# A cross-attention and mixture-of-experts block on eight cores: stacks of 98 rows with maxima opposite rows of ones, and a rebuilt opening

## The chip, the cores and the metric

One Trainium2 chip, all 8 cores; every core works on its own two of the 16 batch elements and none talks to another. The metric is the device time of the slowest core in microseconds.

## The reference, cut to what matters

```python
def reference(x, ctx, ...):                        # x, ctx: (16, 256, 256) fp32
    n = layernorm(x)
    h = mha(n, n, n, Wq1, bq1, ..., causal=True)    # 16 heads of 16
    a = mha(h, ctx, ctx, Wq2, bq2, ..., causal=False)
    x = x + a
    n = layernorm(x)
    s = n @ W_gate + b_gate                          # 8 experts
    w = top-2 of s, the others 0                      # the raw scores are the weights
    return x + sum_e w[:, e] * (relu(n @ W1[e] + b1[e]) @ W2[e] + b2[e])

def mha(xq, xk, xv, ...):
    q, k, v = projections with bias
    w = softmax(q @ k.T / 4)                          # fp32
    return (w @ v) @ Wo + bo
```

## The kernel before, in words

**Precision.** TensorE multiplies in a rounded fp32 (fp32r), so every operand is split in a high part (rounded, written by ScalarE) and a low part (the rest, by VectorE or GpSimd). A product is high x high + high x low + low x high. `product` (L809) has 12 matmuls for a 256x256 result, `half_product` (L817) six.

**Stacks.** Head size is 16, so the parts of a head's product are stacked along the contraction. A key stack `stack_k` has for each head 64 rows: 16 elements times 4 blocks, which are key high, key high, key low and a fourth block of -1. Two heads of a pair (parity 0 and 1) share the 128 rows, the other parity's rows being zero. A query stack `stack_q` has opposite them query high, low, high, and a fourth block that holds zeros and in one row per parity the row maxima. One matmul (L972) then gives the scores of a head. When the row maxima are known, the same stacks multiplied the other way round (L985) give the transposed scores less the maxima, and ScalarE takes the exponent (L500). Projections are evacuated into `staging_q` and `staging_k` (L578, L733) and DMAs on SP's queue bring them into the stacks (L346 keys: six of 128 KB a unit; L362 queries).

**Units and ticks.** There are four units of 16 heads: layer 1 for batch 0 and 1, layer 2 for batch 0 and 1. A hand-set table orders TensorE: at tick `S_START[m] + i` the score of a head, at `T_START[m] + i` its shifted product, at `VALUES_AT` the products with the values, and at `JOBS_AT` everything else, by name: `xt` (transpose of the normalised x), `q1 k1 v1 q2 k2 v2`, `fold` and `foldb` (the first output projection folded into the second query's), `mt` (maxima transposed), `hd`, `ot` (heads' output normalised and transposed), `wo`, `ht`, `gate`, `gt`, `wt`, `bw`, `w1`, `w2`. The other engines walk the same ticks in order. A job in `LATE` is evacuated one tick later. Weight splits (numbered by pair of weights; high on ScalarE, low on GpSimd if in `POOL_SPLITS`, else on VectorE) and loads have tables too. `WARM_UP` and `WARM_AFTER` are fillers, matmuls on zeros (L799) without a result that is used.

**Maxima.** VectorE takes a row maximum of each head's scores (L640 and L643 in layer 1 with the causal mask, L636 in layer 2); after eight heads `mt` transposes them, ScalarE copies them out of PSUM (L541) and sends 8 KB on its own queue into the stack (L507). The shifted product of those heads waits for that.

**The opening.** SP loads x of batch 0, biases, constants, two query and key weights in one DMA, x of batch 1, values' weights, rows, `fold`'s weights, the context and the gate, in this order. GpSimd (`set_blocks`, `set_minus`) zeroes each stack half and sets its 64 rows to -1 and takes the inverse root of the variance (L406) in between. VectorE makes the statistics (L612, L617, L619) and the normalisation (L624).

## Time and profile before

| | |
|---|---|
| three runs | 174.76, 175.79, 173.78 us; median 174.76 |
| profiled execution | 175.21 us; span of its slowest core 173.5 |
| TensorE, matmul / weight load busy | 158.2 / 136.9 us |
| VectorE, ScalarE, GpSimd busy | 110.0, 92.6, 75.0 us |
| chain that ended last | PE 79%, DVE 9%, DMA 5% |

The page gives busy time of each engine (PE is TensorE, DVE VectorE, ACT ScalarE, POOL GpSimd, SP the engine that issues most DMAs; a "q" after a name is its sequencer). Its picture of the span in 40 slices, in tenths of a slice:

```profile
PE   6999189998897999998599999999999999999991
DVE  0588944678989983899157977530575664743343
PEclk9999957999999999999569999999999999999999
DMA  4898425898545455789236000000000000010001
```

PEclk is the clock that TensorE was granted, 9 for full speed (2.4 GHz), 5 for half of it.

### The profile page before, as it was taken

What the parts mean: (1) busy time and instruction counts of PE and PEld (TensorE: products, weight loads), DVE (VectorE), ACT (ScalarE), POOL (GpSimd) and SP (SyncE); (2) the same over time, 40 slices, a digit from 0 to 9 for tenths busy, and PEclk for the clock granted to TensorE, in tenths of its full rate; (3) what the DMA queues carried; (4) which work ended last, traced back from release to release, by engine and by line L of the source; (5) the groups of instructions that cost most, each with busy time, mean ns of one, the idle gap of its engine ahead of it and who ended that gap; (6) DMA issues with size and microseconds to landing.
All of it is one profiled execution on the core that took longest, in us unless ns stands there. A gap on an engine that the chain in (4) does not pass through costs nothing.

```text
span 173.5 us, 3475 instructions; the slowest of 8 cores (168.6 to 173.5 us)
## 1 busy us (share of the span) xinstructions
PE 158.2 (91%) x1248; PEld 136.9 (79%) x1248; DVE 110.0 (63%) x323; ACT 92.6 (53%) x184; POOL 75.0 (43%) x89
## 2 busy tenths in 40 slices
PE   6999189998897999998599999999999999999991
PEld 5788188987575788875596868688999999999991
DVE  0588944678989983899157977530575664743343
ACT  2035034281786789854276868579453445544530
POOL 8554980259689796632200000102522423463320
PEclk9999957999999999999569999999999999999999
DMA  4898425898545455789236000000000000010001
GB/s 108 233 260 256 138 64 84 216 262 204 146 127 128 141 149 137 164 143 297 70 79 158 10 2 4 2 2 4 0 0 0 4 2 4 7 53 4 0 0 60
DMA packets 15708, 16.15 MB, mean 93 GB/s; under 512 B 1515, under 2 KB 14539, under 8 KB 15691
## 3 DMA queue, kind: packets, MB, share of 16 engines
q1 hardware_dynamic: 15611, 15.86, 36.0%
q8 instruction: 10, 0.16, 0.4%
q14 instruction: 7, 0.06, 0.1%
q10 hardware_dynamic: 80, 0.07, 0.1%
HBM read 7.98 MB, written 0.52 MB: 49 GB/s over the span
## 4 chain that ended last, share of the span: by engine, by line
PE 79%; DVE 9%; DMA 5%; ACT 2%; POOL 1%; issue 1%; ACTq 1%; DVEq 0%; POOLq 0%; SPq 0%
PE g_bank L809 21%; PE s_bank L809 10%; PE s_bank L972 10%; PE o_bank L799 9%; PE t_bank L985 9%; PE o_bank L1006 8%; PE g_bank L817 6%; DMA stack_q<-mrow 3%; DVE res L624 3%; DMA stack_q<-staging_q 2%; PE g_bank L927 2%; PE g_bank L952 1%; PE g_bank L933 1%; DVE w_down L607 1%; DVE s_bank L643 1%
## 5 line engine op out<-in xcount | busy, mean ns | idle before, releaser
L500 ACT ACTIVATE prob<-t_bank 128x384 f32<-128x384 f32 (+1 forms) x64 | 32.9, 543 | 10.7 <-PE t_bank L985 9.3
L972 PE MATMUL s_bank<-stack_k,stack_q 128*128 128x256 f32 x128 | 29.3, 314 | 2.4 <-DVE mx L643 1.2
L985 PE MATMUL t_bank<-stack_q,stack_k 128*128 128x256 f32 x128 | 26.6, 298 | 2.7 <-DMA stack_q<-mrow 2.7
L972 PEld LDWEIGHTS s_bank<-stack_k,stack_q 128*128 128x128 f32 x128 | 19.9, 193 | 8.4 <-issue 6.3
L985 PEld LDWEIGHTS t_bank<-stack_q,stack_k 128*128 128x128 f32 x128 | 19.9, 196 | 5.0 <-DMA stack_q<-mrow 3.1
L477 POOL TENSOR_TENSOR staging_q<-raw_own,staging_q 128x512 fp32r<-128x512 f32 x10 | 12.9, 1291 | 22.6 <-ACT staging_q L561 22.5
L636 DVE TENSOR_REDUCE mx<-s_bank 128x2 f32<-128x512 f32 x32 | 20.7, 685 | 2.3 <-PE s_bank L972 1.8
L799 PE MATMUL o_bank<-staging_q 128*128 128x512 f32 x60 | 17.8, 451 | 1.4 <-POOL staging_q L410 1.4
L809 PE MATMUL g_bank<-act_t,w_up 128*128 128x256 f32 x132 | 17.5, 283 | 0.0
L809 PEld LDWEIGHTS g_bank<-act_t,w_up 128*128 128x128 f32 x132 | 16.3, 188 | 0.7 <-issue 0.4
L406 POOL TENSOR_TENSOR rstd<-rstd,cst 128x2 f32<-128x2 f32 x4 | 3.1, 772 | 31.1 <-DVE rstd L619 29.3
L799 PEld LDWEIGHTS o_bank<-staging_q 128*128 128x128 f32 x60 | 12.9, 224 | 4.1 <-POOL staging_q L410 1.4
L817 PE MATMUL g_bank<-act_t,w_att 128*128 128x256 f32 x72 | 11.7, 310 | 4.3 <-DVE w_down L733 4.2
L1006 PE MATMUL o_bank<-prob,val 128*32 128x256 f32 (+1 forms) x256 | 15.4, 358 | 0.0
L472 POOL TENSOR_SCALAR_AFFINE_SELECT prob<-prob 128x256 f32<-128x256 f32 x32 | 13.7, 446 | 3.6 <-ACT prob L500 3.3
L643 DVE CUSTOM_DVE_ANT_0 s_bank<-s_bank,cst 128x256 f32<-128x256 f32 x32 | 14.9, 464 | 0.0
L817 PEld LDWEIGHTS g_bank<-act_t,w_att 128*128 128x128 f32 x72 | 10.4, 212 | 5.0 <-DVE w_down L733 4.4
L726 DVE SCALAR_TENSOR_TENSOR sums<-g_bank,wexp,sums 128x256 f32<-128x256 f32 x20 | 8.8, 479 | 8.1 <-PE g_bank L809 7.9
L578 ACT ACTIVATE staging_q<-g_bank,bias 128x512 fp32r<-128x512 f32 x8 | 5.4, 689 | 11.9 <-PE g_bank L817 8.4
L809 PE MATMUL g_bank<-w_down,staging_q 128*128 128x256 f32 x84 | 11.2, 282 | 0.0
L477 POOL TENSOR_TENSOR o_t<-x_in,o_t 128x512 fp32r<-128x512 f32 x5 | 6.4, 1285 | 10.2 <-ACT o_t L561 10.2
L640 DVE CUSTOM_DVE_ANT_0 s_bank<-s_bank,cst 128x128 f32<-128x128 f32 x32 | 9.7, 304 | 1.8 <-PE s_bank L972 1.6
(146 smaller groups left out, 297.8 us busy)
## 6 DMA issues: line engine op xcount, KB each, us to landing
stack_k<-w_down SPq DMA_DIRECT2D x24, 128.0 KB, 4.1
stack_q<-staging_q SPq DMA_DIRECT2D x8, 256.0 KB, 4.7
sums<-in_w SPq DMA_DIRECT2D x4, 512.0 KB, 5.3
raw_own<-in_w SPq DMA_DIRECT2D x4, 512.0 KB, 4.8
stack_q<-staging_q SPq DMA_DIRECT2D x16, 128.0 KB, 2.7
prob<-in_watt SPq DMA_DIRECT2D x3, 512.0 KB, 7.7
x_in<-in_x SPq DMA_DIRECT2D x2, 256.0 KB, 5.2
prob<-in_ctxT SPq DMA_DIRECT2D x1, 512.0 KB, 10.9
```

What stands on the lines that cost most here:

```text
L472: nc.gpsimd.affine_select(out=diagonal, in_=diagonal, compare_op=ALU.is_ge, fill=0.0, base=0, pattern=[[0, 2], [1, P]], channel_multiplier ...
L477: nc.gpsimd.tensor_tensor(hid[number % HIDDEN][:, LO], relu[number % HIDDEN][:], hid[number % HIDDEN][:, HI], ALU.subtract).then_inc(hid_l ...
L500: nc.scalar.activation(prob[:, h % HALF, low:], t_bank[n % 2][:, low:], ACT.Exp, scale=HD ** -0.5) \
L636: nc.vector.tensor_reduce(mx[q][:, :, col:col + 1], s[:, :].rearrange("p (c k) -> p c k", c=2), AX.X, ALU.max).then_inc(max_done, 1)
L640: nc.vector.tensor_tensor_reduce(out=s[:, 0:P], in0=s[:, 0:P], in1=cst[:, CAUSAL + P:CAUSAL + 2 * P], scale=1.0, scalar=-3e38, op0=ALU.add ...
L643: nc.vector.tensor_tensor_reduce(out=s[:, S:2 * S], in0=s[:, S:2 * S], in1=cst[:, CAUSAL:CAUSAL + 2 * P], scale=1.0, scalar=-3e38, op0=ALU ...
L799: nc.tensor.matmul(o_bank[:], zeros[:, 0:P], zeros, start=True, stop=True)
L809: last = nc.tensor.matmul(g[:, o * D:(o + 1) * D], still[:, a, c, o * P:(o + 1) * P], moving[:, b, c, :], start=(c == 0 and a == b), stop= ...
L817: last = nc.tensor.matmul(g[:, 0:S], weights[:, a, c, o * P:(o + 1) * P], data[:, b, c, :], start=(c == 0 and a == b), stop=(c == C2 - 1 a ...
L972: return nc.tensor.matmul(s_bank[g % 2][:, c * S:(c + 1) * S], stack_q[q][:, at(h), c * P:(c + 1) * P], stack_k[q][:, at(h), h % 2, :], st ...
L985: return nc.tensor.matmul(t_bank[n % 2][:, col:col + S], stack_k[u % B][:, at(h), h % 2, c * P:(c + 1) * P], stack_q[u % B][:, at(h), :], ...
L1006: last = nc.tensor.matmul(o_bank[32 * i:32 * i + 32, lo:base + S], val[q][:, c, h, :], src, start=(c == 0), stop=(c == 1), skip_group_chec ...
```

## The change

- The fourth block is gone. A stack has 98 rows: 48 for each parity and then two, `MAX_ROW` on. There the query stack holds the maxima with their sign turned (ScalarE's copy out of PSUM has scale -1) and the key stack ones in the half of its parity. Scores and shifted products read rows 0 to 97. The query stack's two rows are cleared by a small DMA before each unit (`clear_row`), the ones laid once (`first_ones`).
- Key transfers are eight per unit, one for each pair and parity (96 KB; two halves of one head for the first pair of unit 0), and TensorE waits for each pair. Query transfers have 48 of 64 rows' data, 768 KB a unit; unit 0's first four are issued by ScalarE. The keys' column order is now made in the split (`key_columns`), and their biases are loaded again in that order (`bias_k`).
- Opening: the identity, then key and query weights one by one, ahead of biases, x of batch 1 and the other constants. `fold`'s weights, the context and one row are loaded from ScalarE's queue at ticks 0 to 5. The normalisation is a scalar_tensor_tensor; each batch has its own statistics. GpSimd zeroes three stack halves and VectorE the fourth. `half_product` begins with the data's high part. Ahead of the first transpose there are 20 fillers, four after it, 18 more at four ticks.
- `JOBS_AT`, `VALUES_AT`, `SPLITS_AT`, `POOL_SPLITS`, `LOADS_AT`, `LATE` and `T_START[0]` are new throughout.

```diff
-ROWS = BLOCKS * HD
+ROWS = (BLOCKS - 1) * HD
+MAX_ROW, STACK = 2 * ROWS, 2 * ROWS + 2
...
-T_START = (13, 22, 30, 41, 58, 66, 75, 84)
-WARM_UP = 34
-WARM_AFTER = {-19: 6, 3: 4, 4: 8, 5: 5, 6: 3}
+T_START = (12, 22, 30, 41, 58, 66, 75, 84)
+SPLIT_PAIRS = 1
+WARM_UP, KEEP_WARM = 20, 4
...
-    -19: [("xt", 0)], -5: [("k1", 0)], -4: [("k1", 1), ("foldb", 0), ("v1", 0)], -3: [("q1", 0), ("q1", 1)],
-    -2: [("xt", 1), ("fold", 0), ("k1", 2)], -1: [("k1", 3)], 1: [("q1", 2)], 2: [("q1", 3)], 3: [("v1", 1)],
-    9: [("mt", 0)], 10: [("k2", 0)], 11: [("k2", 1)], 17: [("mt", 1)], 25: [("mt", 2)], 27: [("hd", 0)],
+    -10: [("xt", 0)], -8: [("k1", 0), ("q1", 0)], -7: [("k1", 1)], -6: [("q1", 1)], -5: [("xt", 1)], 1: [("v1", 0)],
+    4: [("k1", 2), ("k1", 3)], 6: [("q1", 2), ("v1", 1)], 8: [("fold", 0), ("mt", 0), ("q1", 3)], 9: [("foldb", 0)],
+    10: [("k2", 0)], 17: [("mt", 1)], 25: [("mt", 2)], 27: [("hd", 0)], 28: [("k2", 1)], 32: [("hd", 1), ("ot", 0)],
...
-EARLY_SPLITS = 2
-POOL_SPLITS = {3, 5, 6, 7, 8, 9, 10, 13, 15, 17, 18, 19}
+EARLY_SPLITS = (1, 0)
+POOL_SPLITS = {3, 6, 9, 10, 13, 15, 17, 19, 20}
...
-    -6: [2], 0: [3], 8: [4, 5, 6], 12: [7], 15: [8], 18: [9], 20: [10], 21: [11], 27: [12], 29: [13], 32: [14],
-    34: [15], 38: [16, 17], 54: [18], 56: [19], 59: [20], 67: [21],
+    -6: [2], 4: [3], 8: [4], 12: [5], 13: [6], 14: [7], 20: [8], 21: [9, 10], 23: [11], 29: [12], 30: [13],
+    31: [14], 38: [15, 16, 17], 57: [18], 59: [19, 20], 79: [21],
 }
-LOADS_AT = {-2: [3], 12: [4], 17: [5], 21: [6], 25: [7], 35: [8], 38: [9], 54: [10]}
...
-KEYS_FILL = (35, 56)
+LOADS_AT = {3: [2], 8: [3], 28: [4, 5], 32: [6], 33: [7], 34: [8], 37: [9], 44: [10]}
...
+FIRST_QUERIES = {-7: 0, -6: 1, -5: 2, -3: 3}
+LN1_STATS, LN1_NORM, REST_AT = -9, -6, 9
+ROW_LOAD, FOLD_LOAD, CTX_LOAD, KEYS2_LOAD = 0, 3, 5, -10
+WARM_AT = {-7: 2, -6: 3, 1: 8, 4: 5}
+KEYS_FILL = (34, 56)
...
+        def queries_fill(engine, u, p, halves):
+
+            q = u % B
+            engine.wait_ge(read["q1" if u < B else "q2"], 2 * q + halves.stop)
+            if u >= B:
+                engine.wait_ge(st_done, H * (q + 1))
+            engine.dma_start(stack_q[q][0:MAX_ROW, 2 * p + halves.start:2 * p + halves.stop, :].bitcast(F32),
+                             staging_q[2 * HD * p:2 * HD * (p + 1), 0:OFFSET, halves, :].bitcast(F32)) \
+                .then_inc(filled_q[halves.start][p], DMA_INC)
...
-                for r in range(OFFSET):
-                    if r == 0:
-                        sp.wait_ge(high[name], 2 * (q + 1))
-                    elif r == K_LOW:
-                        sp.wait_ge(read[name], 2 * (q + 1))
-                    for c in range(2):
-                        sp.dma_start(stack_k[q][ROWS * c + r:ROWS * (c + 1):BLOCKS, :, c, :].bitcast(F32),
-                                     staging_k[ROWS * c:ROWS * (c + 1), r].bitcast(F32)).then_inc(filled_k, DMA_INC)
+                for c in range(2):
+                    sp.dma_start(stack_k[q][ROWS * c:ROWS * (c + 1), c, 2 * p + halves.start:2 * p + halves.stop, :].bitcast(F32),
+                                 staging_k[2 * HD * p + HD * c:2 * HD * p + HD * (c + 1), 0:OFFSET, halves, :].bitcast(F32)) \
+                        .then_inc(filled_k[halves.start][p], DMA_INC)
...
             load_x(0)
-            sp.dma_start(bias[:], bcol).then_inc(const_in, DMA_INC)
-            sp.dma_start(cst[:], const).then_inc(const_in, DMA_INC)
-            load_weights(0)
+            sp.dma_start(cst[:, IDENT:IDENT + P], const[:, IDENT:IDENT + P]).then_inc(ident_in, DMA_INC)
+            for n in EARLY_SPLITS:
+                load_first(n)
+            sp.dma_start(bias[:], bcol).then_inc(bias_in, DMA_INC)
+            sp.dma_start(bias_k[:], bcol[:, BK1:BK2 + 2].rearrange("(e h) n -> h e n", h=PAIRS)).then_inc(bias_k_in, DMA_INC)
             load_x(1)
...
+            clear_row(0)
+            first_ones(0)
+            for p in range(SPLIT_PAIRS):
+                fill_keys(0, p, slice(0, 1))
+            for p in range(SPLIT_PAIRS, PAIRS):
+                fill_keys(0, p, slice(0, 2))
+            for p in range(SPLIT_PAIRS):
+                fill_keys(0, p, slice(1, 2))
+                fill_queries(0, p, slice(1, 2))
+            clear_row(1)
+            first_ones(1)
...
             set_blocks()
-            set_minus(0, 0)
-            pool.wait_ge(const_in, 2 * DMA_INC)
+            nc.gpsimd.memset(power[:], -0.5).then_inc(power_set, 1)
+            set_zero(0, 0)
+            nc.gpsimd.memset(staging_k[:, OFFSET].bitcast(F32), 1.0).then_inc(blocks_set, 1)
+            nc.gpsimd.memset(val[0][:], 1.0).then_inc(val_set[0], 1)
+            pool.wait_ge(power_set, 1)
             root(ln1, 0)
-            set_minus(0, 1)
+            pool.wait_ge(ln1[0], LN_STEPS)
+            nc.gpsimd.memset(val[1][:], 1.0).then_inc(val_set[1], 1)
             root(ln1, 1)
...
                 for t in range(2):
-                    nc.vector.tensor_scalar(dst[:, t, :], src[:, t, :], mv[:, t, 0:1], rstd[:, t:t + 1],
-                                            ALU.subtract, ALU.mult).then_inc(counter, 1)
+                    nc.vector.scalar_tensor_tensor(out=dst[:, t, :], in0=src[:, t, :], scalar=mv[q][:, t, 0:1],
+                                                   in1=rstd[q][:, t:t + 1].to_broadcast([P, D]), op0=ALU.subtract,
+                                                   op1=ALU.mult).then_inc(counter[q], 1)
...
+            nc.vector.memset(stack_k[0][:, 1].bitcast(F32), 0.0).then_inc(half_zero, 1)
             dve.wait_ge(x_loaded[0], DMA_INC)
...
-                return nc.tensor.matmul(s_bank[g % 2][:, c * S:(c + 1) * S], stack_q[q][:, at(h), c * P:(c + 1) * P],
-                                        stack_k[q][:, at(h), h % 2, :], start=True, stop=True)
+                return nc.tensor.matmul(s_bank[g % 2][:, c * S:(c + 1) * S],
+                                        stack_q[q][0:STACK, at(h), c * P:(c + 1) * P],
+                                        stack_k[q][0:STACK, h % 2, at(h), :], start=True, stop=True)
```

## Rows read from the trace of the kernel before

**Rows 1.** Spans and granted clock of the cores.
```profile
core 1: 173.5 us, clock 0.961
core 2: 168.6 us, clock 0.995
```

**Rows 2.** Core 1 by stage: from:to, length, busy microseconds (count), clock, DMA share, GB/s.
```profile
core 1: us, PE busy (x) PEld busy (x) DVE busy (x) ACT busy (x) POOL busy (x), PEclk, DMA share, GB/s
0.00:30.50 30.50, 24.53 (x112) 20.96 (x113) 17.85 (x28) 8.44 (x13) 18.55 (x17) 0.89 0.64 163
...
44.56:64.00 19.44, 17.90 (x161) 13.79 (x162) 18.37 (x92) 15.00 (x34) 16.93 (x28) 1.00 0.48 134
...
78.50:90.00 11.50, 8.68 (x46) 7.40 (x45) 6.87 (x13) 5.05 (x11) 2.55 (x2) 0.70 0.52 140
```

**Rows 3.** Chain of waits, opening: start, length, what.
```profile
1.38 10.84 PE o_bank L799 x34
...
17.25 4.63 DVE res L624 x2
...
26.57 3.80 DMA stack_q<-staging_q
...
30.50 0.71 PE s_bank L972 x4
```

**Rows 4.** VectorE's timeline, opening: start, length, line, operation, idle before.
```profile
4.31 0.75 DVE L612 BATCH_NORM_STATS2 stats<-x_in 128x6 f32<-128x256 f32 x2 [4.31 <-DMA x_in<-in_x]
...
7.44 3.77 DVE L624 TENSOR_SCALAR res<-x_in,mv,rstd 128x256 f32<-128x256 f32 x2 [1.89 <-POOL rstd L406]
```

**Rows 5.** Groups by line and shape: busy us, mean ns of one, idle before.
```profile
L624 DVE TENSOR_SCALAR x_in<-res,mv,rstd 128x256 f32<-128x256 f32 x4 | 1.5, 410 | 1.0 <-POOL rstd L406 1.0
...
L733 DVE SCALAR_TENSOR_TENSOR w_down<-g_bank,bias,w_down 128x256 fp32r<-128x256 f32 x8 | 3.8, 481 | 2.4 <-ACT w_down L578 2.2
...
L414 POOL MEMSET stack_k<- 128x2048 f32 x4 | 7.3, 1817 | 0.1
```

**Rows 6.** Chain of waits around 79 us.
```profile
79.35 5.12 DMA stack_q<-mrow
```

**Rows 7.** SP's DMA issues around 75 us.
```profile
73.99 0.52 SPq L316 DMA_DIRECT2D sums<-in_w  x1
...
75.64 4.69 SPq L346 DMA_DIRECT2D stack_k<-w_down  x6
```

**Rows 8.** TensorE's timeline at 84 us.
```profile
84.51 0.80 PE L985 MATMUL t_bank<-stack_q,stack_k 128*128 128x256 f32 x2 [2.28 <-DMA stack_q<-mrow]
```

**Rows 9.** ScalarE's timeline at 85 us.
```profile
85.19 0.63 ACT L489 ACTIVATE w_down<-sums 128x512 fp32r<-128x512 f32 x1 [3.73 <-DMA stack_k<-w_down]
```

**Rows 10.** Chain of waits: four fillers, and twelve matmuls of 256 columns.
```profile
34.73 0.93 PE o_bank L799 x4
...
89.78 1.40 PE g_bank L809 x12
```

**Rows 11.** Query and key transfers: issue ns min/median/max; landing of queries.
```profile
L362 SPq DMA_DIRECT2D stack_q<-staging_q x24: 542/597/1675, 26.6 to 93.4; - x24
...
DMA to landing us min/median/max: 2.6/2.9/5.4
```

**Rows 12.** Low splits on VectorE, one line: ns min/median/max, first and last start.
```profile
L607 DVE TENSOR_TENSOR w_up<-raw_own,w_up x3: 680/686/693, 59.1 to 88.9; 128x512 fp32r<-128x512 f32 x3
...
L607 DVE TENSOR_TENSOR w_down<-sums,w_down x1: 1766/1766/1766, 52.7 to 52.7; 128x512 fp32r<-128x512 f32 x1
```

**Rows 13.** Chain of waits: pairs of matmuls with 128 rows, after values, and with 24.
```profile
61.76 0.24 PE t_bank L985 x2
...
92.63 0.45 PE s_bank L972 x2
...
135.54 0.43 PE s_bank L946 x2
```

**Rows 14.** TensorE's weight loads, timeline.
```profile
135.47 0.29 PEld L946 LDWEIGHTS s_bank<-b_stack,wexp_stack 24*128 24x128 f32 x2
```

More of the change, by code:

```diff
@@ new lines, in _ @@
+            clear_row(0)
[9 more added lines that the diff above has]
+            first_ones(1)
+            for tick in TICKS:
+                if tick == KEYS2_LOAD:
+                    load_first(3)
+                if tick == REST_AT:
+                    sp.dma_start(rows[:, 1:3], brow[1:3].partition_broadcast(P)).then_inc(rows_in, DMA_INC)
+                    load_gate()
+                for _, name, number in jobs_at(tick - 1):
+                    if (name, number) == ("k1", 3):
+                        for p in range(PAIRS):
+                            fill_keys(1, p, slice(0, 2))
+                    elif (name, number) == ("q1", 3):
+                        for p in range(PAIRS):
+                            fill_queries(1, p, slice(0, 2))
+                    elif name == "q2":
+                        for p in range(PAIRS):
+                            fill_queries(unit("B", number // 2), p, slice(number % 2, number % 2 + 1))
@@ L391, in _ @@
                 for q in range(B):
                     if KEYS_FILL[q] == tick:
-                        fill_keys(unit("B", q))
+                        clear_row(unit("B", q))
+                        for p in range(PAIRS):
+                            fill_keys(unit("B", q), p, slice(0, 2))
                 if B2_REST == tick:
@@ L568, in evacuate @@
                     if name in ("q1", "q2"):
-                        if u and (f == 0 or u - 1 not in BOTH_HALVES):
+                        if u and (f == 0 or u > B):
                             queries_stacked(act, u - 1, f)
+                        if u == 1 and f == 0:
+                            for p in range(SPLIT_PAIRS):
+                                queries_wait(act, 0, 1, p)
                         if name == "q2" and number == 0:
@@ L594, in _ @@
                     weight_high(n)
+                if tick in FIRST_QUERIES:
+                    p = FIRST_QUERIES[tick]
+                    queries_fill(act, 0, p, query_fills(0, p)[0])
+                if tick == ROW_LOAD:
+                    act.dma_start(rows[:, 0], brow[0].partition_broadcast(P)).then_inc(row_in, DMA_INC)
+                if tick == FOLD_LOAD:
+                    load_fold()
+                if tick == CTX_LOAD:
+                    load_ctx()
                 for q in range(B):
@@ L812, in product, with half_product @@
                 return last
-            def half_product(g, weights, data, o):
-                for c in range(C2):
-                    for a, b in ((HI, HI), (HI, LO), (LO, HI)):
+            def half_product(g, weights, data, o, rest_ready=None):
+                for a, b in ((HI, HI), (LO, HI), (HI, LO)):
+                    if b == LO and rest_ready is not None:
+                        pe.wait_ge(*rest_ready)
+                    for c in range(C2):
                         last = nc.tensor.matmul(g[:, 0:S], weights[:, a, c, o * P:(o + 1) * P], data[:, b, c, :],
-                                                start=(c == 0 and a == b), stop=(c == C2 - 1 and a == LO))
+                                                start=(c == 0 and a == b), stop=(c == C2 - 1 and b == LO))
                 return last
@@ L854, in job @@
                         weights_split(pe, weight("att", w))
-                    if number % 2 == 0:
-                        pe.wait_ge(read["xt"], number // 2 + 1)
-                    last = half_product(g, w_att[:, ATT_PLACE[w]], act_t[number // 2], number % 2)
+                    pe.wait_ge(high["xt"], number // 2 + 1)
+                    last = half_product(g, w_att[:, ATT_PLACE[w]], act_t[number // 2], number % 2,
+                                        (read["xt"], number // 2 + 1))
                 elif name == "v1":
```

274 lines of the change are left out of this document (163 added, 111 removed), and 31 rows, old and new, of tables (JOBS_AT, LATE).

## The prediction, made before the change was run

> **What bounds the kernel now.** I read the cores first: the slowest takes 173.5 us, the quickest 168.6 [rows 1]. The stages of core 1 come next [rows 2]. From 107 us on TensorE is full and VectorE half busy: the feed-forward part, which the change only reorders. From 44.56 to 64 TensorE (17.90 of 19.44) and VectorE (18.37) are both full. Two stages have room: the 30.50 us until the first score (24.53 busy, but 40 of those matmuls are fillers on zeros), and 78.5 to 90 (8.68 busy of 11.5, granted clock 0.70).
>
> The chain of waits shows what sets the opening [rows 3]: 34 fillers to 12.2, the transposes, a normalisation of the *second* batch that takes 4.63 us, query and key products, then 3.80 us for the stacks' transfer. Two normalising instructions should take 0.41 us each [rows 5]; the pairs at 7.44 and 17.25 take 3.77 and 4.63 [rows 3, 4] while GpSimd runs memsets of 1.8 us [rows 5]. VectorE stood behind GpSimd, TensorE stood behind VectorE for 4 us, and then the clock fell: a mean of 0.89 over 30.50 us is 6.7 us at its lower level, 1.2 GHz.
>
> In the second stage the first shifted product of layer two waits until 84.51, 2.28 us idle [rows 8], for eight rows of maxima sent at 79.35. These 8 KB take 5.12 us [rows 6], because weight loads (73.99) and the last unit's keys (75.64) are ahead of them [rows 7]. A mean clock of 0.70 over 11.5 us is 6.9 us at the lower level. Core 2, at a mean clock of 0.995, did not fall here.
>
> **The opening, step by step.** Times are of core 1.
> - x lands at 4.31, its statistics end at 5.55 [rows 4]. The square root, 0.69 us, no longer waits for the constants: 6.3. The normalisation becomes a scalar_tensor_tensor, a form that takes 0.48 us on 128x256 [rows 5]: 7.3 instead of 11.2. The new memset on VectorE is in no row; at best it costs nothing, at worst the 1.8 us of GpSimd's of that size [rows 5], which also ends before x lands.
> - Fillers ahead of the transposes go from 34 to 20. The last were fast, 0.93 us for four [rows 10], so 14 fewer take 3.2 us off 12.2: transposes at 9.0, the high half of act_t at 10.1.
> - The key and query weights now stand behind 320 KB, not 466, and are loaded one by one. They were usable at 12.4 and are wanted at 10.1. I take them as just in time; late, they cost up to 2.3. The key biases in 16-byte pieces are issued near 3 us and have seven to land.
> - k1(0), q1(0) and k1(1), six matmuls each at 12 in 1.40 us [rows 10], end at 12.2. ScalarE's high and VectorE's low copies (0.69 and 0.48) leave the first query half ready near 12.8. Its transfer takes 2.6 at least [rows 11] and took 3.80 in the old opening [rows 3]; with 3.4 the **first score starts at 16.2** instead of 30.50. The six key transfers of the other pairs cost SP 0.6 us each [rows 11], their queries go out from ScalarE; the last land near 20, and eight fillers with the 12 matmuls of v1(0) cover TensorE until then. Clearing the maxima's rows and laying the ones is ahead of all this on SP and done by 8.
>
> That is 14.3 us, but work was moved behind the first score.
>
> **First score to first shifted product.** Before: 14.06 us. After, TensorE has 12 scores (2.9 us at 0.24 each), v1 twice (2.8), k1 and q1 of the second batch (2.8), k2(0) (0.7), fold and foldb (2.9), maxima (0.3), 13 fillers (3.0): 15.4 us. VectorE's 11 maxima and copies stay under that. The 8 KB of maxima may stand behind the second batch's keys: 0.4. So this point comes at 32.0, 12.6 earlier; k2(1) (0.7) and one score (0.24) are now behind it: **11.6 gained**, ends 8 and 13.
>
> **Ticks 12 to 33.** Low splits 5, 7, 8 and 18 go from GpSimd to VectorE, 20 the other way; two fall in this stage, where VectorE is full, one just ahead. One costs 0.69 us alone and took 1.77 at 52.7, when GpSimd was at its own splits [rows 12]: 1.4 to 3.5 for two. GpSimd is relieved, so I take the near end: **1.5 lost**. By the Trainium skill (SBUF — State Buffer, "SBUF: two separate sides") a VectorE instruction with two SBUF inputs and a GpSimd instruction that reads SBUF exclude each other for their whole length, and the 1.77 beside 0.69 agrees. By it all three moved splits would meet a block, 5.3 us instead of 1.5.
>
> **Around 79 us.** Load 9 moves from tick 38 to 37 and load 10 from 54 to 44, so 0.5 MB less is ahead of the maxima. ScalarE's split that waited 3.73 us for the last keys [rows 9] moves from tick 56 to 59, behind the first exponents. The stage costs core 1 2.8 us idle and half of the 4.4 busy microseconds at half clock: 5.0. The last keys still start only when the first layer's shifted products are done, so part stays: **3.5 gained**, ends 0 and 5.0.
>
> **What costs nothing.** 98 rows instead of 128: a pair with 24 rows takes 0.43 us, one with 128 takes 0.24 [rows 13], so fewer rows shorten none. Keys go in 32 transfers rather than 24; 4.8 us more of SP's time, hidden where SP waits for results. Four query transfers and three loads hold ScalarE's queue some 5 us, in the opening, where it is busy 8 of 30 us; without that cover they delay the query copies. The minus-one memsets leave GpSimd. A second wait per pair of scores is the sequencer's, behind a running matmul. The tail is reordered under a full TensorE: 0, plus or minus 1.
>
> **Sum.** 11.6 - 1.5 + 3.5 = 13.6 off the profiled 175.21 us (span 173.5, 1.7 around it): 161.6. That execution lies 0.45 above the median of 174.76, so **161.3 us**. Cores like core 2 gain 10.1 and under 1 more, to 158: the slowest stays one with the stall.
>
> **Rivals.**
> 1. *Gain given back on VectorE and in the queues.* The stall stays (+3.5) or the splits block (three at 1.77 for 1.5, +3.8): 165 to 168.6, 167 taken. For it: VectorE at 18.37 of 19.44, and 8 KB that took 5.12. Against: more DMA time before that point. 0.22.
> 2. *Slower: a change of row count empties the array.* Going from 128 to 24 rows, the pair costs 0.43, not 0.24 [rows 13], and its weight load starts at 135.47, when the matmuls before it are ending [rows 14], not under them: 0.19 a switch. The chain goes between scores or shifted products and 128-row or value work 67 times from 44.5 to 118 us and about 20 times before. 87 x 0.19 = 16.5: 177.8. Above 0.16 a switch the kernel is slower than before. Against: switches from the 32-column values pay already (0.45 [rows 13]), and 98 rows may count as full height; no row shows a height between 24 and 128. 0.07. By the Trainium skill (TensorE: Matmul & The Clock Gate, "The mechanism") the array is addressed in strips of 32 rows; 98 rows take all four, as 128 do.
> 3. *The opening's gain is eaten whole.* Late weights and a low clock through ticks 0 to 11: 13 us of work at half speed add 13, 174.3. For it: the clock fell after TensorE stood in the old opening; against: 24 fillers and packed products. 0.03.
> 4. *Better.* The first score at 14.5, the stall gone whole, the splits hidden: 161.3 - 1.7 - 1.5 - 1.1 = 157. 0.08.
>
> The forecast has 0.60 and its own range is 158.5 to 164.5.
>
> **Chances and range.** 1% (1.7 us) is what this measurement tells from none. Faster is the forecast with rivals 1 and 4: 0.90; slower is most of rival 2: 0.06; same is the rest of 2 and rival 3: 0.04. The range runs from rival 4's 157 to rival 1's end, 169, and leaves out rivals 2 and 3 and the tails.
>
> **What would show it.** First score near 16 and first shifted product near 32; a normalising pair near 1 us; pairs at 98 rows next to 128-row work at 0.24 (0.43 is rival 2); no stretch at the lower clock between the fillers and the first layer's end; TensorE's wait for the maxima at tick 58 under 1.5 us; VectorE's low splits at 0.7, not 1.8, in ticks 12 to 33. I am wrong if the first score comes after 20, if from it to the first shifted product are over 18, or if the 129 us from there to the end do not shorten.

## The result and the profile after

The changed kernel takes **181.69 us** (median of four runs, 179.31 to 183.26) against 174.45 (four runs of the kernel before beside it, 173.78 to 175.79): a ratio of 1.036, with a 95% interval of 1.023 to 1.049. It is slower by 4%; 161.3 was forecast. In some executions an eight-core program is in a second, slower state: medians here are over all executions, ratios over those in the fast state alone, and a run with only one of these has no ratio.

I cut every core's span at the same pieces of TensorE work: the first score (L972 before, L1098 after), the first shifted product (L985, L1114), the first product of layer two's query (`q2`, from `o_t`), the first `ht`, and TensorE's last matmul. Means over the eight cores of the profiled execution, in us:

| segment | before | after | difference | forecast |
|---|---|---|---|---|
| to the first score | 29.9 | 15.8 | -14.1 | -14.3 |
| to the first shifted product | 14.5 | 24.2 | +9.7 | +1.7 |
| to the first `q2` | 21.3 | 29.0 | +7.7 | +2.5 |
| to the first `ht` | 44.6 | 46.4 | +1.8 | -3.5 |
| to the last matmul | 56.9 | 57.4 | +0.5 | 0 |
| end | 167.3 | 172.8 | +5.5 | -13.6 |

(The forecast's 0.94 for k2(1) and a score stands here in the third line, beside the 1.5 for the splits.) The opening gave all that was promised, and the three segments behind it took back 19. The slowest core, by stage (columns as in [rows 2]):

```profile
core 0: 180.2 us, clock 0.922
```
```profile
core 0: us, PE busy (x) PEld busy (x) DVE busy (x) ACT busy (x) POOL busy (x), PEclk, DMA share, GB/s
15.77:42.39 26.62, 19.49 (x110) 17.09 (x110) 12.54 (x54) 7.03 (x12) 6.79 (x5) 0.88 0.91 212
42.39:71.50 29.11, 26.12 (x197) 21.13 (x197) 23.84 (x102) 18.34 (x41) 18.33 (x33) 0.70 0.40 103
```
```profile
10.00:14.00 4.00, 3.70 (x27) 3.23 (x25) 3.29 (x11) 2.35 (x4) 0.70 (x1) 1.00 0.06 10
```

In the first line the transfers are the full resource (share 0.91), and TensorE has 7.1 us without work. The last line is what lies ahead of it: for four microseconds the transfer engines carried almost nothing. In the second TensorE looks full, but at a mean clock of 0.70: 29.11 times 0.30, over 0.5, is 17.5 us at the lower level.

**Where the first wait comes from.** The chain of waits on core 0, from the key transfers to the first shifted product:

```profile
15.66 1.22 SPq L394
17.00 2.04 SPq L394
19.08 0.96 SPq L394
...
20.76 6.92 DMA stack_k<-w_down
27.83 0.70 ACT w_down L671
...
35.20 1.21 ACTq L598
...
37.56 0.63 ACT act_t L710
38.26 1.73 POOL act_t L533
40.12 1.62 PE g_bank L937 x6
```

SP needs 9.54 us to issue ten key transfers, 1 to 2 us for single ones; the last lands at 27.7 (24.9 to 28.4 over the cores). ScalarE's timeline shows who waited:

```profile
16.96 2.09 ACTq L699 DMA_DIRECT2D rows<-in_brow  x1
19.08 1.01 ACTq L678 DMA_DIRECT2D prob<-in_watt  x1
27.83 1.27 ACT L671 ACTIVATE w_down<-g_bank,bias_k 128x512 fp32r<-128x512 f32 x2 [11.61 <-DMA stack_k<-w_down]
...
29.00 0.37 ACTq L675 DMA_DIRECT2D prob<-in_ctxT  x1
```

The copy of k1(2) may not overwrite the staging before the keys are out, so ScalarE stood for 11.61 us, and behind it in its queue stood the *load* of the context, issued only at 29.00 and landed at 33.5. Its *split* (L710) stood further back in the same queue, behind the fold's copy and the maxima's DMA, and started at 37.56, 4 us after the landing. TensorE's timeline has the wait at the end of this, and a second one, ten microseconds on:

```profile
40.12 1.62 PE L937 MATMUL g_bank<-act_t,w_att 128*128 128x256 f32 x6 [3.03 <-POOL act_t L533]
...
50.41 0.59 PE L1077 MATMUL g_bank<-cst,mx 128*8 128x128 f32 x2 [2.46 <-DVE mx L759]
```

**The second wait** is a low split on VectorE. VectorE and GpSimd at that time (two timelines):

```profile
44.49 0.68 DVE L720 TENSOR_TENSOR w_att<-raw_own,w_att 128x512 fp32r<-128x512 f32 x1
...
46.31 3.30 DVE L720 TENSOR_TENSOR w_down<-sums,w_down 128x512 fp32r<-128x512 f32 x1
```
```profile
46.72 1.27 POOL L545 TENSOR_TENSOR w_up<-sums,w_up 128x512 fp32r<-128x512 f32 x1
47.95 1.92 POOL L552 TENSOR_SCALAR_AFFINE_SELECT prob<-prob 128x256 f32<-128x256 f32 x4
```

The same form takes 0.68 and 3.30 us, and 3.30 on all eight cores; the long one starts 0.4 us ahead of these five instructions of GpSimd, which follow one another without a gap, and ends 0.26 us before the last of them does. That GpSimd held it is read off these two timelines; no run isolates it. The last of the eight heads' maxima that TensorE transposes next stands behind it. From within the first wait on, TensorE was granted 1.2 GHz for 17 to 20.5 us on every core (39.4 to 59.9 on core 0); the second wait lies inside this stretch.

### The profile page after: what moved, and what is told of

Read it like the earlier page. It is cut to its first block, busy times and chain, and to the rows that moved or that the text cites. A ratio compares the mean times of both kernels' runs of the same rounds, so it can differ in the third digit from the quotient of the medians.

```text
span 180.2 us, 3502 instructions; the slowest of 8 cores (172.6 to 180.2 us)
## 1 busy us (share of the span) xinstructions
PE 159.6 (89%) x1230; PEld 137.9 (77%) x1230; DVE 109.1 (61%) x327; ACT 93.2 (52%) x184; POOL 64.4 (36%) x83
## 4 chain that ended last, share of the span: by engine, by line
PE 65%; DMA 10%; DVE 8%; SPq 7%; ACT 4%; issue 3%; POOL 1%; ACTq 1%; DVEq 0%
PE g_bank L927 21%; PE s_bank L927 10%; PE s_bank L1098 8%; PE t_bank L1114 7%; PE o_bank L1135 7%; DMA stack_k<-w_down 6%; SPq L394 6%; PE g_bank L937 4%; DMA prob<-in_watt 3%; PE g_bank L1052 2%; DVE w_down L720 2%; DMA stack_q<-wexp_stack 1%; ACT w_down L671 1%; DVE s_bank L759 1%; PE g_bank L1003 1%
## 5 line engine op out<-in xcount | busy, mean ns | idle before, releaser
L591 ACT ACTIVATE prob<-t_bank 128x384 f32<-128x384 f32 (+1 forms) x64 | 33.3, 544 | 14.5 <-PE t_bank L1114 13.3
L1098 PE MATMUL s_bank<-stack_k,stack_q 98*128 98x256 f32 x128 | 32.1, 344 | 2.8 <-DVE mx L759 2.0
L1114 PE MATMUL t_bank<-stack_q,stack_k 98*128 98x256 f32 x128 | 29.4, 321 | 0.9 <-ACT prob L591 0.7
L1098 PEld LDWEIGHTS s_bank<-stack_k,stack_q 98*128 98x128 f32 x128 | 23.1, 226 | 8.3 <-issue 5.3
L1114 PEld LDWEIGHTS t_bank<-stack_q,stack_k 98*128 98x128 f32 x128 | 22.3, 218 | 3.7 <-ACT prob L591 2.3
L552 POOL TENSOR_SCALAR_AFFINE_SELECT prob<-prob 128x256 f32<-128x256 f32 x32 | 14.1, 452 | 15.6 <-ACT prob L591 15.6
L671 ACT ACTIVATE w_down<-g_bank,bias_k 128x512 fp32r<-128x512 f32 x8 | 5.4, 688 | 19.1 <-DMA stack_k<-w_down 14.3
L937 PE MATMUL g_bank<-act_t,w_att 128*128 128x256 f32 x72 | 11.3, 300 | 3.4 <-POOL act_t L533 3.0
L917 PE MATMUL o_bank<-staging_q 128*128 128x512 f32 x42 | 12.7, 448 | 1.4 <-POOL staging_q L486 1.4
L937 PEld LDWEIGHTS g_bank<-act_t,w_att 128*128 128x128 f32 x72 | 9.9, 201 | 4.3 <-issue 3.2
L482 POOL TENSOR_TENSOR rstd<-rstd,power 128x2 f32<-128x2 f32 x4 | 2.8, 696 | 26.2 <-DVE rstd L732 26.2
L927 PE MATMUL g_bank<-w_att,act_t 128*128 128x256 f32 x48 | 7.9, 322 | 4.4 <-DVE w_down L849 3.2
L1135 PEld LDWEIGHTS o_bank<-prob,val 128*32 128x32 f32 x256 | 7.0, 115 | 5.6 <-issue 1.1
L917 PEld LDWEIGHTS o_bank<-staging_q 128*128 128x128 f32 x42 | 8.8, 222 | 3.1 <-POOL staging_q L486 1.4
```

What stands on the lines that cost most here:

```text
L552: nc.gpsimd.affine_select(out=diagonal, in_=diagonal, compare_op=ALU.is_ge, fill=0.0, base=0, pattern=[[0, 2], [1, P]], channel_multiplier ...
L591: nc.scalar.activation(prob[:, h % HALF, low:], t_bank[n % 2][:, low:], ACT.Exp, scale=HD ** -0.5) \
L917: nc.tensor.matmul(o_bank[:], zeros[:, 0:P], zeros, start=True, stop=True)
L927: last = nc.tensor.matmul(g[:, o * D:(o + 1) * D], still[:, a, c, o * P:(o + 1) * P], moving[:, b, c, :], start=(c == 0 and a == b), stop= ...
L937: last = nc.tensor.matmul(g[:, 0:S], weights[:, a, c, o * P:(o + 1) * P], data[:, b, c, :], start=(c == 0 and a == b), stop=(c == C2 - 1 a ...
L1098: return nc.tensor.matmul(s_bank[g % 2][:, c * S:(c + 1) * S], stack_q[q][0:STACK, at(h), c * P:(c + 1) * P], stack_k[q][0:STACK, h % 2, a ...
```

## Experiments

Ratios are to the kernel before, run on the same chip. Milestones are means over the cores, as in the table.

### 98 rows alone, and 128 rows in the kernel after

```diff
-    stack_q[q][:, at(h), ...], stack_k[q][:, at(h), h % 2, :]
+    stack_q[q][0:98, at(h), ...], stack_k[q][0:98, at(h), h % 2, :]
```

(These are the lines of the first run, for the scores; the shifted products are cut alike. It leaves rows 98 to 127 of the old stacks out of its sums. The second run has the opposite edit in the kernel after.)

> The kernel before, whose scores and shifted products read only rows 0 to 97 of its stacks (rows 98 to 127, part of the second parity's keys and its maxima in part, are left out of the sums; everything else, transfers and order, is as before). Theory A, the low clock of the changed kernel from 34 to 54 us comes from matmuls with fewer rows, which count for less with whatever grants the clock: here too the clock should stay low longer than before after TensorE has stood (over 10 us instead of 6.8 near 20 and near 80 us), and the time rise by 3 to 8 us. Theory B, the low clock there follows from TensorE's own standing (two gaps of 3.0 and 2.5 us) and the row count has no part: the same time as before within 1%, low stretches of 3.4 or 6.8 us. If a change of row count emptied the array, 12 to 16 us slower.

Measured: 176.24 us, ratio 1.005 (1.001 to 1.010); all five segments within 0.4 us of before. So there is no such price of a switch; rival 2's 16.5 us would be 1.09.
The kernel after says the same, here around transposes (L1052, 128 rows) and a projection (L937), in core 0's chain of waits:

```profile
61.65 0.24 PE t_bank L1114 x2
61.89 0.44 PE g_bank L1052 x4
62.33 0.24 PE s_bank L1098 x2
62.57 0.24 PE t_bank L1114 x2
62.81 0.72 PE g_bank L937 x6
63.53 0.24 PE s_bank L1098 x2
```

> The changed kernel, whose scores and shifted products read all 128 rows of the stacks again; rows 98 to 127 are zeros (the first clearing of each batch's query stack brings 256 KB of zeros instead of 16). Theory A (rows): the low stretch of 17 to 20 us shrinks to 7 or less and the time falls by 5 us or more. Theory B (gaps): both gaps are still there, the low stretch is 17 to 20 us and the time is that of the changed kernel within 1.5%.

Measured: 181.5, 1.035 (1.025 to 1.045), the same as after. Both waits stayed (2.9 to 3.1 and 3.1 us). The lower clock around them shrank to two stretches of 3.4 or 6.8 us, the two segments there and behind were 1.0 and 1.2 us shorter, and the first shifted product came 1.9 us later; this kernel also moves 0.5 MB more of zeros. Neither theory came out whole. The number of rows doesn't make the kernel slower as a whole; whether it has a part in how long the clock stayed low, these two runs can't tell.

### The three splits back on GpSimd

```diff
-POOL_SPLITS = {3, 6, 9, 10, 13, 15, 17, 19, 20}
+POOL_SPLITS = {3, 5, 6, 7, 8, 9, 10, 13, 15, 17, 19, 20}
```

> The changed kernel with the low splits 5, 7 and 8 on GpSimd again (as in the kernel before). Theory C, a VectorE split that stands behind GpSimd (3.16 us at 46.45 on the slowest core, where 0.69 is its length alone) makes the second gap of TensorE, 2.46 us ahead of the second set of maxima, and that gap prolongs the low clock: the split line on VectorE loses its 3.16, the gap falls under 1 us, the low stretch shrinks by 3.4 to 10 us and the kernel gains 3 to 7 us. Rival, the gap only moves to GpSimd, whose masking of the exponents is then late: no more than 1 us gained.

Measured: 181.68, 1.042 (1.032 to 1.052). TensorE's wait for the maxima went, and another came in its place, by ScalarE's and TensorE's timelines of core 0:

```profile
53.69 0.63 ACT L576 ACTIVATE w_up<-sums 128x512 fp32r<-128x512 f32 x1 [3.80 <-DMA sums<-in_w]
```
```profile
54.75 0.80 PE L1114 MATMUL t_bank<-stack_q,stack_k 98*128 98x256 f32 x2 [3.51 <-ACT prob L591]
```

ScalarE waited for a weight load, the exponents behind it waited too, and TensorE for them. One cause removed alone showed nothing.

### The context and the other loads early

```diff
             load_first(2)
+            sp.dma_start(fold_raw, ...)
+            sp.dma_start(ctx_raw, ...)
             clear_row(0)
             first_ones(0)
+            sp.dma_start(rows[:, 0], brow[0].partition_broadcast(P))    # second run only
```

> The changed kernel with the loads of the folded weights and of the context issued by SP right behind the third weight, ahead of all stack transfers, not by ScalarE at ticks 3 and 5. Theory D, ScalarE's queue in tick order holds the context's load behind an evacuation that waits for unit 0's last keys (ScalarE idle 11.6 us until 27.8), so the context lands at 33.5 and TensorE stands 3.0 us at 37 for its split: that gap goes, the keys' last transfer takes about 4 us instead of 6.9, the first shifted product moves from 38 to 42 us down to 34 to 36 and the kernel gains 5 to 10 us, part of it from the clock. Rival, 1 MB more ahead of the keys delays them as much: first shifted product later than 38, no gain.

Measured: 181.03, 1.035 (1.026 to 1.044); the first shifted product came 1.4 us earlier, at 38.6, and nothing was left of it at the end.

> The kernel after, with the three loads that ScalarE issued at ticks 0, 3 and 5 (one row broadcast, the weights to be folded, the context) issued by SP ahead of the keys of unit 0. Theory C (while ScalarE issues the broadcast row and the folded weights, SP's key transfers are issued slowly and land late, and ScalarE, waiting for them, issues the context only at 29 us): the ten key issues take 6 us instead of 9.5, the last keys land near 22 to 23 instead of 27.7, the second query's product comes at 33 to 35 instead of 40, the first shifted product 4 to 6 us earlier than 40.0 in the mean. Rival (the transfers themselves are the limit; the bytes only change places): the first score comes 1 to 2 us later, the last keys land at 26 to 28 again and the first shifted product moves by under 2 us.

Measured: 181.29 against 174.63 (no ratio), no gain. SP's ten key issues still took 8.79 us: the rows and folded weights on ScalarE's queue weren't what made them slow. The other half of theory C held: the last keys landed at 22.7 in the mean instead of 26.7, and ScalarE's copy of k1(2) now waited for TensorE (8.91 us, to 25.30), not for keys. Yet the first shifted product came 0.9 us earlier and not 4 to 6, and the wait of 3.0 us ahead of k2(0) was still there, though the context had landed at 14.4. For the context's split had its own place in ScalarE's queue, at tick 8, behind the fold's copy, the maxima and their DMA. The chain of waits on core 0:

```profile
31.78 0.60 ACT w_att L626
32.38 0.26 ACT mrow L635
32.66 1.21 ACTq L601
...
35.72 1.73 POOL act_t L536
37.59 1.62 PE g_bank L927 x6
```

### The clock: fillers in the two waits

```diff
-WARM_AT = {-7: 2, -6: 3, 1: 8, 4: 5}
+WARM_AT = {-7: 2, -6: 3, 1: 8, 4: 5, 9: 13, 16: 10}
```

> The kernel after, with 23 more fillers: 13 at tick 9, ahead of TensorE's wait for the second query's operands (3.0 us), and 10 at tick 16, ahead of its wait for the maxima (2.5 us). Theory B (the clock that falls after these two waits costs time of its own): no stretch at the lower clock between 20 and 70 us, instead of 17 to 20 us of it on every core; first shifted product unchanged near 40 (a mean over the cores), the segment from there to the first query product of layer two falls from 29.0 to 23 to 26 us, and the kernel ends 3 to 6 us earlier. Rival (VectorE, ScalarE and the transfers set the pace of this segment whatever the clock): the clock stays up and the segment stays at 28 to 29 us; the kernel gains under 1 us.

Measured: **177.84**, 1.017 (1.006 to 1.027), 3.9 us below 181.69 (3.4 by the ratios). First shifted product at 40.2 as before it; the next segment 26.6 instead of 29.0, the one after 45.4 instead of 46.4. Core 1's third segment, with that of the kernel before ahead of it:

```profile
44.56:66.10 21.54, 19.93 (x186) 15.26 (x187) 19.44 (x93) 16.51 (x38) 18.20 (x30) 1.00 0.51 138
41.90:68.13 26.23, 23.35 (x209) 18.54 (x207) 22.68 (x102) 18.61 (x41) 17.82 (x33) 1.00 0.52 132
```

A clock of 1.00, and 23.35 us of TensorE work, 2.4 of it fillers, where the kernel after has 26.12 on core 0 and 26.17 on core 1. So the lower clock added about 5 us of TensorE's time, of which 2.4 were on the path here and 1.0 behind. Theory B holds by its gain, though single stretches of 3.4 us at the lower clock are left on five cores and the segment lies just outside its 23 to 26. It explains a fifth of the 19 us. The other 4.7 us of this core's segment are 2.4 of fillers in place of the second wait, 1.0 more of TensorE's own work (0.94 was forecast) and 1.3 of other waits.

### The context's split early, and what is left

```diff
-CTX_SPLIT = (8, 9)
+CTX_SPLIT = (5, 9)
-WARM_AT = {-7: 2, -6: 3, 1: 8, 4: 5, 9: 13, 16: 10}
+WARM_AT = {-7: 2, -6: 3, 1: 8, 4: 5, 9: 4, 16: 10}
```

(The lines in front are those of the fillers' run; the early loads above are in as well.)

> The kernel after with the early loads of the earlier run, 4 fillers at tick 9 and 10 at tick 16, and ScalarE's split of the first context at tick 5 instead of 8 (GpSimd's at 6). Theory F (what makes the first shifted product late is the order of ScalarE's queue: the context's split for k2(0) stands behind the fold's copy, the maxima's copy and their DMA of 1.2 us, at 35 us): TensorE's wait of 3.0 us ahead of k2(0) goes, the first shifted product comes in the mean at 36 to 37 instead of 39 to 40, and with the clock up in the next segment the kernel ends at 173 to 176. Rival (TensorE's own work between the first score and this point, with its waits for VectorE, is what takes 22 us): first shifted product at 38.5 or later, 177 or more.

Measured: 178.03 against 175.44 (no ratio; 178.01, 178.04, 178.93 and 174.63). No core has the wait ahead of k2(0) any more, and the segment took 20.4 us instead of 24.2. The first shifted product came at 37.2, and in the runs that share this opening at 37.3 (splits back), 36.9 (k2(2) later) and 36.2 (no fillers), nearer to F's 36 to 37 than to its rival's 38.5. The end reached F's 173 to 176 in one execution of four, and the four runs that build on this one have medians of 176.8 to 178.0. These are their edits, one to a line; the fourth run has the last two together:

```diff
+POOL_SPLITS = {3, 5, 6, 7, 8, ...}; LOADS_AT = {3: [2, 3], 28: [4, 5], ...}   # splits back, load 3 early
+WARM_AT = {-7: 2, -6: 3, 9: 4, 16: 10}                                       # no fillers among the scores
+    34: [("mt", 3), ("ot", 1)], ... 38: [("k2", 2)], ...                       # k2(2) at tick 38
```

> As the run with the context's split at tick 5, and splits 5, 7 and 8 back on GpSimd, with load 3 issued at tick 3 instead of 8, so that GpSimd's part is not late as it was when only the splits were moved. Theory G (the segment from first shifted product to the first query product of layer two, 26.6 us with the clock up against 21.3 before, is long because VectorE's splits there are blocked by GpSimd): this segment falls to 22 to 24 us and the kernel ends 2 to 4 us earlier than its companion. Rival (the order of the jobs there makes it long, with k2(1) and its copies now in the full part): it stays at 25 to 26 us.

Measured: 178.01, 1.018 (1.009 to 1.027); the third segment 27.3, as without the edit (27.4). Theory G as put falls. With the split gone from VectorE, TensorE on core 0 waited for the second batch's maxima instead:

```profile
50.15 0.51 PE L1104 MATMUL t_bank<-stack_q,stack_k 98*128 98x256 f32 x2 [1.78 <-DMA stack_q<-wexp_stack]
```

> As the run with the context's split at tick 5, without the 13 fillers at ticks 1 and 4. Theory H (between first score and first shifted product TensorE's own work sets the pace, the fillers' 3.3 us with it): the segment, 20.4 us in the mean, falls to 17 to 18 us and the kernel ends 2 to 3 us earlier. Rival (VectorE's maxima and copies, and ScalarE's queue, set it): the waits for VectorE grow by what the fillers took, the segment stays at 20 to 20.5 us, and the clock may fall in it, by which the kernel is the same or up to 2 us slower.

Measured: 176.97, 1.013 (1.009 to 1.017). The segment took 19.7, not 17 to 18. On core 1 TensorE has 14.13 us of work in it, 1.0 of that the four fillers left, and 17.99 pass:

```profile
16.63:34.62 17.99, 14.13 (x100) 12.82 (x101) 12.60 (x56) 6.81 (x11) 6.04 (x4) 1.00 0.77 199
```

The fillers mostly filled waits. H falls, and its rival, which had 20 to 20.5, is nearer.

> As the run with the context's split at tick 5, with the product k2(2) at tick 38 instead of 34. Theory I (ScalarE's copy of k2(2) waits until the eight key transfers of unit 2, which start when the stack comes free at 56 us, have been issued and landed, 9 us; exponents and q2 wait behind it, TensorE stands 1.4 to 1.9 us near 67 and the clock falls on some cores): the wait near 67 goes, no stretch at the lower clock from 66 to 72 us, and the segment from the first query product of layer two to the first gate transpose falls from 47.1 to 43 to 45 us; 2 to 3 us off. Rival (eight transfers of 0.6 us and more keep SP from the loads and queries behind them, whatever the order of the products): segment 46 or more.

Measured: 176.76, 1.013 (1.000 to 1.025); the fourth segment 47.1. The wait moved to the next product, core 3:

```profile
71.24 1.65 PE L927 MATMUL g_bank<-act_t,w_att 128*128 128x256 f32 x6 [2.28 <-DVE w_down L839]
```

> Both edits of the two runs beside it. If both theories hold, their gains add: 4 to 6 us less than the 178.0 of the run with the context's split at tick 5, 172 to 174, for the first time not slower than the kernel before. If both rivals hold: 177 to 179.

Measured: 177.07, 1.013 (1.002 to 1.024), the 177 of both rivals. No order of jobs tried here makes the kernel after as fast as the one before, and which order these ticks need stays open.

### Parts of the change in the kernel before

```diff
-                    nc.vector.tensor_scalar(dst[:, t, :], src[:, t, :], mv[:, t, 0:1], rstd[:, t:t + 1],
-                                            ALU.subtract, ALU.mult)
+                    nc.vector.scalar_tensor_tensor(..., in1=rstd[:, t:t + 1].to_broadcast([P, D]), ...)
```

> The kernel before, with one part of the change alone: the normalisation as a scalar_tensor_tensor instead of a tensor_scalar. Theory D (a tensor_scalar on SBUF data is held up by GpSimd's memsets, this form is not): the two normalising pairs take about 1 us instead of 3.8 and 4.6, the first score comes at 26 to 28 instead of 29.9 and the kernel is 2 to 4 us faster, if the queue of ticks behind it does not give the gain back. Rival (the opening is set by the loads of weights and the transfers of the stacks): the pairs are short, the first score comes at 29 to 30, and the time stays within 1 us.

Measured: **170.86**, 0.975 (0.967 to 0.984). VectorE's timeline on core 1, for the 3.77 and 4.63 of [rows 3, 4]:

```profile
7.47 0.88 DVE L624 SCALAR_TENSOR_TENSOR res<-x_in,mv,rstd 128x256 f32<-128x256 f32 x2 [2.51 <-POOL rstd L406]
...
16.56 0.87 DVE L624 SCALAR_TENSOR_TENSOR res<-x_in,mv,rstd 128x256 f32<-128x256 f32 x2
```

First score at 26.3 in the mean, and the 3.6 us arrive at the end. GpSimd's memsets are unchanged, so it was the old form of VectorE's instruction that was held up. By the Trainium skill (SBUF — State Buffer, "SBUF: two separate sides") a VectorE instruction with two SBUF inputs is excluded only by a GpSimd instruction that reads SBUF; a memset reads none, and 0.87 us beside one agrees.

```diff
-    ... 54: [18], 56: [19], 59: [20], ...        LOADS_AT ... 38: [9], 54: [10]
+    ... 54: [18], 59: [19, 20], ...              LOADS_AT ... 37: [9], 44: [10]
```

> The kernel before, with the part of the change around 79 us alone: load 9 at tick 37 instead of 38, load 10 at tick 44 instead of 54, split 19 at tick 59 instead of 56. Theory E (the 8 KB of maxima are late because the weight load and the last keys are ahead of them): their transfer takes 3 us instead of 5.1, TensorE's wait on core 1 falls from 2.3 us to under 1, the low clock of 3.4 to 6.8 us near 80 us on some cores goes, and the slowest core ends 1.5 to 3.5 us earlier. Rival (the keys alone keep the transfer engines busy): the transfer still takes 4 to 5 us and the time stays within 1 us.

Measured: **172.59**, 0.985 (0.977 to 0.994); the fourth segment 42.4 instead of 44.6. For the rows of [rows 6, 8], on core 1:

```profile
79.34 3.23 DMA stack_q<-mrow
```
```profile
82.61 0.51 PE L985 MATMUL t_bank<-stack_q,stack_k 128*128 128x256 f32 x2 [0.39 <-DMA stack_q<-mrow]
```

> The kernel before with both parts that gained alone: the scalar_tensor_tensor normalisation (3.8 us off alone) and the earlier loads 9 and 10 with the later split 19 (2.0 us off alone). If they are two separate stalls (they lie 40 us apart): 5 to 6 us off, about 168.8, first score in the mean near 26.3 and the segment from the first query product of layer two to the first gate transpose near 42.4. Rival (the second gain came from cores that wait for the same disturbed transfers, which the first part already mends): under 4.5 us off.

Measured: **168.74**, 0.967 (0.959 to 0.976). They add.

```diff
-    -4: [("k1", 1), ("foldb", 0), ("v1", 0)], -3: [("q1", 0), ("q1", 1)], -2: [("xt", 1), ("fold", 0), ...
+    -4: [("k1", 1), ("q1", 0), ("q1", 1)], -3: [("v1", 0)], -2: [("xt", 1), ("foldb", 0), ("fold", 0), ...   # queries first
+    -4: [("k1", 1), ("v1", 0)], -3: [("q1", 0), ("q1", 1)], -2: [("xt", 1), ("foldb", 0), ("fold", 0), ...   # bias later
```

> As the run with both parts, and in the opening the product q1(0), q1(1) of the first batch placed ahead of the folded bias and v1(0). In the trace with the new normalisation TensorE's queue stood at the folded bias until its weights landed at 15.3 us, after a transfer of 10.3 us, and the queries were only behind it (copied at 18.9, sent at 20.9, landed at 24.7). Expected: queries sent near 19 to 20 (SP still issues six key transfers ahead of them), first score 1 to 3 us earlier than with both parts alone, and 0.5 to 2.5 us less in all. Rival (the keys' transfers, not the queries, set the first score): no change within 0.5 us.

Measured: 169.61, 0.976 (0.964 to 0.987), a miss. The queries' copies went ahead of the second keys', SP began its keys at 18.6 instead of 16.1 on core 0 and TensorE stood 2.48 us. Three cores were at the lower clock for 6.8 us there and four for 3.4; with both parts alone it was two, for 3.4. First score 27.3 instead of 25.5.

> The kernel before with the new normalisation and the earlier loads and later split, and the folded bias's product (its weights land at 15.3 to 16 us) moved from tick -4, ahead of v1(0) and the queries, to tick -2, behind them; keys stay first, unlike in the run with the queries first. Expected: v1(0) starts at 14.6, the queries are sent at 19.3 (right behind SP's six key transfers) instead of 20.9 to 22.7, the first score in the mean at 23 to 24 instead of 25.5, 1 to 2 us off the 168.7 of the run with both parts. Rival (SP's key transfers or VectorE's queue move with it, as in the run with the queries first): first score 25 or later, no gain.

Measured: **167.17**, 0.956 (0.949 to 0.964), first score 24.6 for 23 to 24 expected. It is 1.6 us below the run with both parts, though the two intervals overlap. The queries now leave right behind the keys, and they are what the score waits for. This version is faster than both kernels of the change.

### Eight key transfers instead of six

```diff
-KEY_DMAS = 2 * OFFSET
+KEY_DMAS = 2 * OFFSET + 2        # and the low part's two transfers cut in halves
```

> The kernel before with the new normalisation, the earlier loads, the later split and the later folded bias (167.2 us), and with eight key transfers a unit instead of six: the two of the low part are cut in halves, the bytes are the same. SP's issue of two more takes 1.2 us a unit, at a row's 0.6 us each. Theory J (SP's time for the keys is on the path of each unit): the first score comes 1 to 1.2 us later, and the kernel takes 168.2 to 170, with a wait of ScalarE or TensorE for the keys of unit 2 near 62 to 66 us. Rival (SP has the time: a unit's keys are wanted later than they land, except in the opening): 1 us in the opening at most, 167 to 168.3, and no new wait in the middle; the kernel after is then held there by when its keys start and not by how many they are.

Measured: 169.29, 0.971 (0.966 to 0.976) against 0.956 (0.949 to 0.964) without: 2.1 us, 2.6 by the ratios. First score 0.9 later, third segment 0.6 longer, fourth 0.5. SP's issues for unit 2 (4.85 us for six without the edit) and ScalarE's wait for them, on core 0:

```profile
55.33 6.32 SPq L349 DMA_DIRECT2D stack_k<-w_down  x8
```
```profile
63.33 0.69 ACT L581 ACTIVATE w_down<-g_bank,bias 128x512 fp32r<-128x512 f32 x1 [0.57 <-DMA stack_k<-w_down]
```

In the kernel after the same place on core 0 has 5.64 us of issues from 64.84 and a wait of 2.67. Theory J holds.

## Why the prediction was wrong, by its own steps

- **The opening: right up to the first score.** It came at 15.8 in the mean for 16.2. On core 0 the first normalising pair took 0.88 us for "about 1", the transposes began at 7.9 for 9.0, and the keys' product at 9.5 for 10.1. The normalisation's part is shown alone: 3.8 us of the time. The last sentence of that step was wrong: the keys' transfers, at "0.6 us each" and the last landing "near 20", took SP 0.95 each on core 0, and the last landed at 26.7 in the mean of the cores.
- **First score to first shifted product: the step that failed.** I added TensorE's own instructions, 15.4 us, and wrote that VectorE stays under that; 24.2 were measured. The work was a little under-sized (12.4 without fillers, 13.1 measured on core 1), but that was not what failed: TensorE doesn't bind this stage. Before, it starts at 30 us, when the opening's loads are over; at 16 us, half of the ten key transfers, the rows, the folded weights and the context are still to come (share 0.91). "Four query transfers and three loads hold ScalarE's queue some 5 us, in the opening, where it is busy 8 of 30 us" counted the time of the issues and not what stands *ahead* in a queue: 11.61 us of waiting in front of the context's load, and the fold's copy and the maxima's DMA in front of its split. The loads' place gave back 1.8 of the 9.7 us, the split's place 2.0 more and taking the fillers out 0.7; at the first shifted product 2.8 of the first two are left, since the first score then comes 1 us later. The remaining 5 us are divided over waits of 0.5 to 1.5 us for VectorE and transfers, and no run isolates them.
- **Ticks 12 to 33: mis-sized, and its cover misjudged.** I took 1.5 us for two splits because GpSimd was relieved. The three cost 0.68, 3.30 and 0.69: it was not relieved in those ticks, its split of load 3 and four selects ran back to back. The rule of the Trainium skill (SBUF — State Buffer, "SBUF: two separate sides") that I set beside the sum gave 5.3 for the three. The 4.7 measured is near it by luck, as two of the three met no block and one met a long one. But the splits weren't what made the segment 7.7 us longer: back on GpSimd they left it at 29.5, and with the clock up at 27.3. Of the 7.7, 2.4 are the clock's; the rest is by core 1's rows above 2.4 of the second wait, 1.0 of work moved here, as forecast, and 1.3 of smaller waits. Which queue makes those no run isolates.
- **The clock: wrong.** I forecast no stretch at the lower level between fillers and the end of the first layer. There were 17 to 20.5 us around waits of 3.03 and 2.46 us; they cost 3.4 to 3.9. The old opening had shown this after a wait of 4 us; I had used it to price the gain and not to price new waits.
- **Around 79 us: mechanism right, gain given back.** Alone it is worth 2.0 us for 3.5 forecast, and the fourth segment takes 42.4 us, where the kernel after has 46.4. There core 0 has no wait for the maxima either, but 2.52 us at 75 us, behind the keys' copy of k2(2); seven cores have such a wait, of 1.4 to 2.9, and every core has 1.03 more ahead of a transposition (L1058) at 83 to 90 us. The run with the maxima's part alone has neither.
- **"What costs nothing": half right.** 98 rows cost 0.5% (at most 1.0% by the interval), and the pairs next to other work take 0.24. The tail is 0.5, within its bounds. But the eight key transfers a unit, put at nothing "where SP waits for results", cost 2.1 us in a kernel otherwise good.
- **Rivals.** Rival 1 named two of the three mechanisms that came (blocked splits, queues), and stopped at 169, since it priced them one by one. Rival 3 named the low clock from ticks 0 to 11; it came, but for the most part from tick 9 on, and late weights had no part in it. Their sum was the case to draw. Rival 2, to which I gave most of the chance of slower, is refuted by the 98-row run.

## What to carry to other kernels

When a stage is pulled forward by 14 us, everything that used to be finished by then must be asked for again: list the transfers still to land and, for each load that is issued from a compute engine's queue, the wait of the instruction ahead of it. Price a new wait of TensorE of two or three microseconds with the chance of a lower clock behind it: the one of 2.9 to 3.3 us had it on all eight cores here, while the one of 2.52 at 75 us on core 0 had none behind it. And take a large change apart: two of its edits, put alone into the old kernel, are worth 3.3%, while the whole is worth minus 3.6%.

## What the hardware showed that I had not expected

- VectorE's low split, 0.69 us alone, took 3.30 us on every core, past the end of one GpSimd instruction (1.27) and into the last of four more (1.92 together) that followed without a gap.
- With one edit in the kernel after, no cause showed in the time: the splits, the context and all the loads each moved a wait and left 181.0 to 181.7 us. Only the fillers, which filled both waits, moved it.
